# Scaled k and q by VectorE, block clearing by ScalarE, and a new order of the work in a gated delta-rule layer

### Which function is being tuned?

```python
q, k, v = silu(x @ Wq), silu(x @ Wk), silu(x @ Wv)       # x after a layer norm
log_f = log_sigmoid(x @ Wf1 @ Wf2); beta = 2 * sigmoid(x @ Wbeta)
k = k / sqrt(sum(k * k) + EPS); k_ = -beta * k            # 8 heads of 128
# two steps per token, interleaved: (gk, a, b, k, v, q)
#   (log_f, k_*exp(log_f), k, 0, 0, 0) and (0, k_, k, k, v, q)
def step(S, g, a, b, k, v, q):                            # S: 128 x 128 per head
    S = exp(g)[:, None] * S + a[:, None] * (b @ S)[None, :] + k[:, None] * v[None, :]
    return S, q @ S
y = out * sigmoid(x @ Wog1 @ Wog2); y = y / sqrt(mean(y * y) + EPS) * norm_w
x = x + y @ Wo
x = x + relu(layernorm(x) @ w1 + b1) @ w2 + b2            # width 4096
```

### Which lines change?

`Bt`, `qd` and `Kt` are made by VectorE (`dve_mul`) for macro n, at the merge of m and right ahead of `M` of n, where GpSimd made them for d at the end of the round before; the exponentials `E` move with them on ScalarE. ScalarE clears the blocks (`act_clear`), in three copies of a zero column instead of four memsets. TensorE does `Z1`, `U1`, `Z2`, `U2` with at most one dense product between two of them, then `M`, and the products for `k`, `v`, `beta` and `f2` come later in the round. The scans of VectorE move from the state update to the end of the elimination. `v` has one buffer instead of two, and the squares of k have a tile of their own, `ksq`, instead of lying in `y`. In `Z2` only rows 64 to 127 are contracted.

```diff
             k = sb(ca, "k", [128, 2048], BF16)
-            v = [sb(ca, f"v{i}", [128, 2048], BF16) for i in range(2)]
+            v = sb(ca, "v", [128, 2048], BF16)
             y = sb(ca, "y", [128, 2048], BF16)
+            ksq = sb(ca, "ksq", [128, 2048], BF16)
...
-                            e.wait_ge(g_z, 4 * m)
+                            e.wait_ge(a_z, 3 * m)
...
                     m, n, d = it, it + 1, it + 2
                     vm, vn, vd = valid(m), valid(n), valid(d)
                     if vm:
-                        pe_gate(e, m)
-                    if vd:
-                        pe_qk(e, d, "q", 0)
-                        pe_qk(e, d, "q", 1)
-                    if vm:
                         for hp in range(4):
                             pe_merge(e, m, "Z1", hp)
-                    for half in range(2):
-                        if vd:
-                            pe_qk(e, d, "q", 2 + half)
-                        if vm:
-                            pe_merge(e, m, "U1", 2 * half)
-                            pe_merge(e, m, "U1", 2 * half + 1)
-                    for half in range(2):
-                        if vd:
-                            pe_qk(e, d, "k", half)
-                        if vm:
-                            pe_merge(e, m, "Z2", 2 * half)
-                            pe_merge(e, m, "Z2", 2 * half + 1)
-                    for half in range(2):
-                        if vd:
-                            pe_qk(e, d, "k", 2 + half)
-                        if vm:
-                            pe_merge(e, m, "U2", 2 * half)
-                            pe_merge(e, m, "U2", 2 * half + 1)
-                    if vd:
-                        pe_fo(e, d)
-                        pe_ss(e, d)
+                    if vd:
+                        pe_qk(e, d, "q", 0)
+                    if vm:
+                        for hp in range(4):
+                            pe_merge(e, m, "U1", hp)
+                    if vd:
+                        pe_qk(e, d, "q", 1)
+                    if vm:
+                        for hp in range(4):
+                            pe_merge(e, m, "Z2", hp)
+                    if vd:
+                        pe_qk(e, d, "q", 2)
+                    if vm:
+                        for hp in range(4):
+                            pe_merge(e, m, "U2", hp)
                     if vn:
                         pe_M(e, n)
-                    if vd:
-                        for i in range(4):
-                            pe_v(e, d, i)
-                        pe_be(e, d)
+                    if vm:
+                        pe_gate(e, m)
+                    if vd:
+                        pe_qk(e, d, "q", 3)
+                        pe_qk(e, d, "k", 0)
                     if vm:
                         pe_R(e, m, 0)
                     if vd:
-                        pe_f2(e, d, 0)
-                        pe_f2(e, d, 1)
+                        pe_qk(e, d, "k", 1)
                     if vm:
                         pe_W(e, m, 0)
                         pe_SO(e, m, 0)
                     if vd:
-                        pe_f2(e, d, 2)
-                        pe_f2(e, d, 3)
+                        pe_qk(e, d, "k", 2)
                     if vm:
                         pe_R(e, m, 1)
+                    if vd:
+                        pe_qk(e, d, "k", 3)
+                    if vm:
                         pe_W(e, m, 1)
                         pe_SO(e, m, 1)
                     if vn:
                         pe_Kt(e, n)
                     if vd:
-                        pe_steps(e, d)
+                        pe_ss(e, d)
+                        pe_fo(e, d)
                     if vm:
                         pe_rs(e, m)
+                    if vd:
+                        for i in range(4):
+                            pe_v(e, d, i)
+                        pe_be(e, d)
+                        for hp in range(4):
+                            pe_f2(e, d, hp)
                     if valid(it + 3):
                         pe_lt(e, it + 3)
                     if vm:
                         pe_out(e, m)
+                    if vd:
+                        pe_steps(e, d)
 
...
+            def dve_mul(e, n, hp):
+
+                us = slice(hp * 1024, (hp + 1) * 1024)
+                ks = k[:, hp * 512:(hp + 1) * 512].rearrange("p (u t) -> p u t", t=C)
+                k2 = ks.unsqueeze(3).broadcast_to((128, 8, C, 2))
+                j = 8 * n + 2 * hp
+                Em, Ep = E[j % NE], E[(j + 1) % NE]
+                b, f = USE["k", n, hp]
+                e.wait_ge(bank_read[b], f)
+                b, f = USE["q", n, hp]
+                e.wait_ge(bank_read[b], f)
+                if n >= 2:
+                    b, f = USE["R", n - 2, 1, hp]
+                    e.wait_ge(bank_full[b], f)
+                    b, f = USE["O", n - 2, 1, hp // 2]
+                    e.wait_ge(bank_full[b], f)
+                if n:
+                    b, f = USE["Aq", n - 1, hp]
+                    e.wait_ge(bank_full[b], f)
+                e.wait_ge(a_e, j + 1)
+                e.tensor_tensor(Bt[n % 2][:, us].rearrange("p (u t s) -> p u t s", t=C, s=2), k2,
+                                two_steps(Em, 0, C), ALU.mult).then_inc(v_mul, 1)
+                e.tensor_tensor(un(qd[n % 2][:, hp * 512:(hp + 1) * 512], C),
+                                un(q[:, hp * 512:(hp + 1) * 512], C),
+                                un(Em[:], C + 1)[:, :, 1:C + 1], ALU.mult).then_inc(v_mul, 1)
+                e.wait_ge(a_e, j + 2)
+                e.tensor_tensor(Kt[:, us].rearrange("p (u t s) -> p u t s", t=C, s=2), k2,
+                                two_steps(Ep, 0, C), ALU.mult).then_inc(v_mul, 1)
...
-                            if valid(m + 2):
-                                sb_, sn = USE["ss", m + 2]
-                                e.wait_ge(bank_full[sb_], sn)
...
                     vm, vn, vd, vl = valid(m), valid(n), valid(d), valid(it + 3)
                     if vl:
                         dve_stats(e, it + 3)
-                    if vm:
-                        dve_merge(e, m)
-                    if vd:
-                        dve_ss(e, d)
                     if vn:
+                        dve_mul(e, n, 0)
+                    if vm:
+                        dve_merge(e, m, 0)
+                    if vn:
+                        dve_mul(e, n, 1)
+                    if vm:
+                        dve_merge(e, m, 1)
+                    if vn:
+                        dve_mul(e, n, 2)
+                        dve_mul(e, n, 3)
                         dve_M(e, n)
                         dve_compact(e, n)
                     if vm:
-                        dve_R(e, m, 0)
-                    if vm:
-                        dve_SO(e, m, 0)
-                    if vm:
-                        dve_R(e, m, 1)
-                    if vd:
-                        dve_scan(e, d, 0)
-                        dve_scan(e, d, 1)
-                    if vm:
-                        dve_SO(e, m, 1)
-                    if vd:
-                        dve_scan(e, d, 2)
-                        dve_scan(e, d, 3)
-                        dve_c(e, d)
+                        for c in range(2):
+                            dve_R(e, m, c)
+                            dve_SO(e, m, c)
                     if vn:
                         for hp in range(4):
                             dve_Aq(e, n, hp)
-                        elim(e, n, 0, 11)
-                    if vd:
-                        dve_steps(e, d)
+                    if vd:
+                        dve_ss(e, d)
+                    if vn:
+                        elim(e, n, 0, 10)
+                    if vm:
+                        dve_hl(e, m)
                     if vl:
                         dve_norm(e, it + 3)
                     if vn:
-                        elim(e, n, 11, 15)
-                    if vm:
-                        dve_hl(e, m)
+                        elim(e, n, 10, 14)
                     if vl:
                         dve_lt(e, it + 3)
-                    if vn:
-                        elim(e, n, 15, 17)
                     for half in range(2):
                         if vm:
                             dve_bc(e, m, 2 * half)
                             dve_bc(e, m, 2 * half + 1)
                         if vn:
-                            elim(e, n, 17 + 7 * half, 24 + 7 * half)
+                            elim(e, n, 14 + 4 * half, 18 + 4 * half)
+                    for half in range(2):
+                        if vd:
+                            dve_scan(e, d, 2 * half)
+                            dve_scan(e, d, 2 * half + 1)
+                        if vn and half == 0:
+                            elim(e, n, 22, 26)
+                    if vd:
+                        dve_c(e, d)
+                    if vn:
+                        elim(e, n, 26, 31)
```

(204 more changed lines are left out.)

44 lines of the change are left out of this document (4 added, 40 removed).

### What did one profiled run look like?

The page is one execution under the profiler, slowest core; times in us unless marked ns, Lnnn a source line. Parts: engine busy times, 40 slices in busy tenths (PEclk is TensorE's granted clock), DMA queues, the critical chain, the costliest instruction groups (busy, mean ns, idle before and its releaser), DMA issues.

```text
span 3024.2 us, 52928 instructions; the slowest of 8 cores (2972.8 to 3024.2 us)
## 1 busy us (share of the span) xinstructions
PE 2002.9 (66%) x17733; PEld 1393.5 (46%) x17733; DVE 1554.0 (51%) x2517; ACT 1108.5 (37%) x2134; POOL 903.3 (30%) x590
## 2 busy tenths in 40 slices
PE   3535734366434745745745745562999999999999
PEld 2324523254232533533533523431666766766765
DVE  1677781877827777788778677750111111111110
ACT  1335532364323634534634534440222322322322
POOL 1335240541505345245245245310311211211200
PEclk7667866687666967867967967766999999999999
DMA  9512339233193322322322311008111211211200
GB/s 186 181 49 104 135 68 136 88 115 127 49 146 98 134 73 89 133 77 85 133 84 78 134 49 57 22 22 299 56 43 43 84 43 47 80 43 52 75 15 28
DMA packets 60307, 269.11 MB, mean 89 GB/s; under 512 B 10097, under 2 KB 10385, under 8 KB 51602
## 3 DMA queue, kind: packets, MB, share of 16 engines
q1 hardware_dynamic: 52978, 241.60, 23.6%
q0 software_dynamic: 7072, 24.13, 6.3%
HBM read 239.52 MB, written 58.72 MB: 99 GB/s over the span
## 4 chain that ended last, share of the span: by engine, by line
PE 51%; DVE 23%; issue 10%; DMA 8%; ACT 4%; another core or an unknown queue 2%; POOL 1%; DVEq 1%; SPq 0%; ACTq 0%; POOLq 0%
PE PB L1583 15%; PE PB L1569 15%; DVE tmp L651 7%; DVE Tl L653 7%; PE PB L272 6%; PE PB L311 4%; PE PB L497 4%; DVE lam L685 2%; DMA WB<-wbf_Wk 2%; DMA W_bf<-wbf_w 2%; PE PB L382 2%; POOL S0f L1208 1%; DMA WA<-Wv 1%; DMA x2scratch<-W 1%
## 5 line engine op out<-in xcount | busy, mean ns | idle before, releaser
L1569 PE MATMUL PB<-lnTB,W_bf 128*128 128x256 bf16 x4096 | 460.0, 274 | 40.2 <-ACT hfm L1467 39.2
L1467 ACT ACTIVATE hfm<-PB,b1c 128x256 bf16<-128x256 f32 x512 | 241.8, 473 | 637.4 <-PE PB L1569 636.8
L1583 PE MATMUL PB<-W_bf,hfm 128*128 128x512 bf16 x2048 | 444.6, 379 | 0.0
L1569 PEld LDWEIGHTS PB<-lnTB,W_bf 128*128 128x128 bf16 x4096 | 401.8, 98 | 92.3 <-issue 40.7
L1583 PEld LDWEIGHTS PB<-W_bf,hfm 128*128 128x128 bf16 x2048 | 200.4, 98 | 238.2
L1200 POOL TENSOR_TENSOR S0b<-S0f,dcol 128x512 bf16<-128x512 f32 x64 | 90.5, 1422 | 730.2 <-DVE S0f L751 723.5
L1514 DVE TENSOR_TENSOR xB<-PB,xB 128x512 f32<-128x512 f32 x64 | 44.3, 692 | 504.3 <-PE PB L1583 504.3
L653 DVE TENSOR_TENSOR Tl<-Tl,tmp 128x31 f32<-128x31 f32 (+15 forms) x496 | 266.4, 537 | 53.1 <-DVE tmp L651 1.8
L1522 POOL TENSOR_TENSOR xB<-xB,xR 128x1024 f32<-128x1024 f32 x32 | 74.9, 2360 | 701.5 <-DMA xR<-x 701.5
L651 DVE TENSOR_TENSOR tmp<-Tl,cTf 128x31 f32<-128x31 f32 (+15 forms) x496 | 244.7, 493 | 45.9 <-DVE Tl L653 2.8
L1176 POOL TENSOR_TENSOR Bt<-k,E 128x1024 bf16<-128x1024 bf16 x64 | 129.5, 2023 | 381.2 <-ACT E L973 376.6
(11 more groups left out here) (152 smaller groups left out, 3677.4 us busy)
## 6 DMA issues: line engine op xcount, KB each, us to landing
WA<-wbf_Wq SPq DMA_DIRECT2D x15, 2048.0 KB, 8.5
WA<-wbf_Wv SPq DMA_DIRECT2D x15, 2048.0 KB, 9.1
WB<-wbf_Wo SPq DMA_DIRECT2D x14, 2048.0 KB, 8.4
WB<-wbf_Wk SPq DMA_DIRECT2D x13, 2048.0 KB, 9.1
xs<-x SPq DMA_DIRECT2D x16, 1024.0 KB, 5.4
x2scratch<-W SPq DMA_DIRECT2D x64, 256.0 KB, 2.3
wbf_w<-w POOLq DMA_DIRECT2D x2, 8192.0 KB, 92.7
xB<-x2scratch SPq DMA_DIRECT2D x16, 1024.0 KB, 4.9
```

The source lines that it names most:

```text
L1467: e.activation(hfm[:, hs * MACRO:(hs + 1) * MACRO], PS[UPB[i % 3]][:, 0:MACRO], AF.Relu, bias=b1c[:, hs:hs + 1]).then_inc(s_h, 1)
L1569: t = e.matmul(PS[UPB[i % 3]][:, 0:MACRO], W1[:, kk * FFN + hs * 128:kk * FFN + (hs + 1) * 128], lnTB[m % 2][:, kk * MACRO:(kk + 1) * MACR ...
L1583: t = e.matmul(PS[DNB[i]][:], hfm[:, hs * MACRO + s * 128:hs * MACRO + (s + 1) * 128], W2[:, hs * D + j * 512:hs * D + (j + 1) * 512], sta ...
```

### How long did it take before?

| what | before |
|---|---|
| median of 3 runs | 3023.52 us (3023.17 to 3219.24) |
| the profiled execution | 3025.71 us |
| its span on the slowest core (core 4) | 3024.2 us |
| spans of the cores | 2972.8 to 3024.2 us |
| busy PE, DVE, ACT, POOL | 2002.9, 1554.0, 1108.5, 903.3 us |
| chain of waits, shares | PE 51%, DVE 23%, issue 10%, DMA 8%, ACT 4% |
| one round in the middle (layer-norm statistics to the same of the next round) | 1001.29 to 1117.15 us, 115.9 us |

### What did the forecast say?

VectorE was taken to set the recurrence's round. Gains of 16.9 us less 9 us of new waits gave about 8 us a round, 125 us over 15.5 rounds, hence 2900 us, range 2805 to 2995.

### Faster or slower?

Faster: a run takes 5.8% less time than it did.

| what | before | after |
|---|---|---|
| median | 3025.47 us | 2851.86 us |
| ratio, with 95% interval | | 0.9422 (0.9408 to 0.9435) |
| profiled execution / its span | 3025.71 / 3024.2 us | 2851.86 / 2850.3 us |
| first matmul of the feed-forward | 2071.7 us | 1895.4 us |
| feed-forward, from there to the end of the span | 952.5 us | 954.9 us |

The medians are over 6 runs each. The kernel is 5.8% faster, and all of it lies in the recurrence. A round is measured from one start of VectorE's layer-norm statistics to the next in the timeline. Two rounds are long in every kernel here, and the large DMAs that convert the feed-forward weights run in them. The mean of the ordinary rounds leaves out the first three intervals, the long rounds and the one right behind each.

The account below looks back on a forecast made before the run.

Parts of the forecast that it names:

- the removal of an overlap: Recurrence: GpSimd's products leave the elimination's side; beside them a step of 207 elements takes 1.92 us, later 0.38 us.
- back in the elimination: VectorE's elimination: nine slowed instructions take 14.8 us, at their later durations 3.4 us, so 11.4 us come back.
- the copies behind the transposes: VectorE's copies running beside the same GpSimd products: should give back about 2.5 us more.
- the scan and small instructions: VectorE's scan and small instructions: should give back about 1 us.
- The scaled products: Twelve products added to VectorE: 1.2 us for each of eight wide, 0.67 us for each of four narrow, 12.3 us.
- `M` was to begin 2 us earlier in the round: Merge: from the end of the old elimination's copies to `M`, 24 us would become about 22, 2 us less.
- The wait for the root mean square: VectorE's `dve_hl` now waits for ScalarE behind `v`: some 6 us lost.
- The wait in the state update: The scan no longer covers VectorE's second state update: some 3 us lost.
- The sum was 8 us a round: Whole round: 16.9 us gained less 9 us of new waits, about 8 us a round.
- VectorE works about 97 of 115.9 us: In the one round read in the recurrence, VectorE sets the round and works about 97 of its 115.9 us.
- It multiplied 8 us by 15.5: Recurrence: about 8 us a round over 15.5 rounds gives 125 us; the feed-forward stays as it is.
- The rival: Low-clock `v` delays broadcasts, scaled products hold up merge: 16 us new waits, about 3010 us; chances 0.22 within 2%, 0.07 slower.

### Why was the prediction right?

The forecast was 2900 us (2805 to 2995), faster by the removal of an overlap, and the kernel took 2851.86 us, 174 us less than before. The direction and the cause are confirmed; the gain was forecast at 125 us. Below, a round is the time from one macro's layer-norm statistics on VectorE to the next, and the ordinary round is the mean of eight rounds away from the start and from the two long ones.

**The main cause.** GpSimd's scaled products ran beside VectorE's elimination and held it up. With them cut to one column in the old kernel, and nothing else changed, the ordinary round fell from 112.5 to 101.7 us and the kernel from 3019.87 to 2868.59 us. With products of the same sizes put back beside the elimination of the new kernel, its ordinary round rose from 103.5 to 113.8 us and the kernel to 3021.98 us. The change takes this overlap away. The Trainium skill, page "SBUF — State Buffer", section "Who interferes with whom", says that a VectorE instruction with two SBUF inputs contends with a GpSimd instruction that reads SBUF, and calls the contention an exclusive lock. The traces agree: a step of 207 elements took 1.92 us beside a product of 2.05 us and 0.38 us alone, while copies from PSUM took 0.41 us beside such products in a kernel that has GpSimd make them at the merge.

**Where the round's 9.0 us come from.** In the old kernel the end of the hold-up alone gives 10.8 us. The products on VectorE take that again where they stand inside the elimination: with only the engine changed and the old order kept, the ordinary round was 112.5 us, no shorter than before. Placed at the merge, in the new order of all engines, they lie in the time in which VectorE stood still 6.8 us for `U1` and 8.8 us ahead of `M`, and the round is 9.0 us shorter than with the old order (112.5 to 103.5 us).

**The terms one by one.** Forecast was 11.4 us back in the elimination; the group means give 10.5. Forecast was 2.5 us for the copies behind the transposes; they fell from 5.0 to 2.7 us, so 2.2. Forecast was 1 us for the scan and small instructions; the scans gave 2.6 us and three small instructions 1.8 us. The scaled products were put at 12.3 us and take 12.8 us. `M` was to begin 2 us earlier in the round; it begins 20.8 us behind the statistics where it was 24.0, so 3.2 us. The wait for the root mean square was put at 6 us; it is 85.1 / 14 = 6.1 us. The wait in the state update was put at 3 us; it grew from 17.9 / 13 = 1.4 to 54.0 / 14 = 3.9 us, so 2.5. The wait for `Aq`, which grew from 0.6 to 3.3 us a round, was not foreseen. The sum was 8 us a round, and 9.0 was measured; the measured terms add up to about 9 as well (10.5 + 2.2 + 2.6 + 1.8 + 3.2 - 6.1 - 2.5 - 2.7). That the sum came so near is in part luck: the scans and small instructions gave 3.4 us more than forecast, and the unforeseen wait for `Aq` took 2.7 us of it. The prediction's reading that VectorE works about 97 of 115.9 us counts the gaps of some 0.1 us between the elimination's instructions as work; its busy time there is 89.3 us.

**The term that was missing.** The two long rounds shrank from 333.6 to 281.4 us together, 52 us and not 2 x 9. GpSimd, whose list no longer has the products and their waits in front, issues the two conversions of the feed-forward weights 51 us into a round; before, it came to them at the round's end, 111 us into it, just ahead of the load of `Wv`. So about 34 us of the 174 have nothing to do with the elimination. The kernel with the products cut to one column shows the difference: their waits stayed, the conversion still came at the round's end, and its long rounds shrank by 9.2 and 12.0 us, about as much as the ordinary ones. In the old kernel, with only these two DMAs issued earlier, the time was 2980.83 us, 40 us less. The profile before showed the trace of it: 63.1 us of TensorE's idle time in front of the `v` products ended with the load of `Wv`, in two waits of 30.8 and 32.3 us. A forecast read from one ordinary round cannot see such rounds. It multiplied 8 us by 15.5; with 9.0 us and the 34 us it would have been 174 us.

**Two readings that the runs corrected.** The engine is not what counts. With GpSimd making the products at the new place, the kernel took 2825.19 us, 27 us less than the change itself (20 us if each is compared with the kernel before on its own chips). At the merge VectorE works from PSUM or transposes one operand, and these instructions took as long as without a neighbour (0.41 and 0.43 us). And an experiment on TensorE's order, with three q products ahead of the merge's products, took 2911.67 us although `Z1` was not late: TensorE's first product of `M` came while VectorE was still at its scaled products, released GpSimd's product for `v`, and this held up VectorE by 3.4 us in the round read, of the 4.3 us by which the ordinary round is longer. The order of TensorE in the change matters by what it sets off on GpSimd.

**The rival** that the prediction named was a chain of new waits of 16 us in place of 9 a round, through slow products for `v` at the low clock. The new waits are 6.1 + 2.5 + 2.7 = 11.3 us. In the round read, the products for `v` ran at 6.85 us for 31, as fast as before (7.07 us for 32), and TensorE had worked without a wait for 5 us up to them; the granted clock over them (1065.6 to 1072.4 us) is 1.00, the 2.4 GHz level, and 0.86 over the 22 us around them (1058 to 1080 us).

**What stays open.** Why the version with GpSimd at the merge is only 0.9 us a round shorter than the change, although its `M` begins 5.2 us earlier, was isolated only in part. In the round read, 2.9 us are gone by the end of the copies of `M`, which took 9.7 us from the start of `M` where the change took 6.8: two more waits inside `M`, of 0.9 us each, the second for GpSimd's last quarter, and the four copies of `M`, which took 2.71 us beside GpSimd's product for `v` where they took 1.77. The rest was not traced. The clearing by ScalarE, the single buffer of `v` and the shorter contraction in `Z2` were not tried alone.

### What carries over to other kernels?

Where VectorE works on two operands in SBUF in short steps, look in the two timelines for steps whose duration is that of the GpSimd instruction beside them; moving GpSimd's work next to VectorE's PSUM reads was worth more here than giving it to VectorE. Before taking a term from one round, list the lengths of all rounds: the few long ones can hold a fifth of the gain. And after a reorder, check what the earlier end of a product releases.

### What did the runs show of the hardware?

- The hold-up goes one for one: with back-to-back GpSimd products, one two-operand VectorE instruction ends just behind each, be it 0.22 or 0.39 us long by itself. Beside such short steps GpSimd loses little: a product of 1024 elements takes 2.05 us beside the elimination and 1.94 us beside the merge. Beside longer instructions it loses too: four of its state products took 5.91 us with VectorE's scans beside them (1043.74 us before) and 4.05 us in the kernel after (1049.06 us).
- Tiny instructions suffer as much. An instruction on 128x16 elements took 0.94 us in the mean beside GpSimd's state products (`ceb`, L700 before) and 0.15 us alone (L734 after).
- GpSimd's clearing of tiles did not hold up the elimination: steps of 112 and 135 elements beside its memsets (1062 to 1066 us before) took 0.28 and 0.30 us, as they do later without a neighbour. The Trainium skill, page "SBUF — State Buffer", section "Who interferes with whom", says so for two-input instructions of VectorE beside a GpSimd instruction that only writes.
- Beside a conversion DMA from HBM to HBM of some 90 us, a weight load of 2 MB took 62 us instead of about 9.
- A copy of one operand can be held up too, and hold GpSimd up: of the two casts of 32x1024 elements into `TT` (1007.64 us after), the first, begun 0.1 us ahead of GpSimd's clearing of `Tl`, took 0.68 us and the second 1.43 us; the clearing took 1.49 us, where it took 0.95 us before.
